# Row of 1/sqrt at a batch's end, sums of absolute weights spread anew, fp32 sums of x for two tiles

**Profile.** One profiled execution on the slowest core, in us unless ns is written; L12 is line 12 of the kernel. 1 busy time (PEld: TensorE's weight loads), 2 busy tenths in 40 slices (PEclk: granted clock), 3 DMA queues, 4 the chain that ended last, 5 costly groups with the idle time before them and its releaser, 6 DMA issues.

```text
span 1385.3 us, 18470 instructions; the slowest of 8 cores (1380.5 to 1385.3 us)
## 1 busy us (share of the span) xinstructions
PE 1239.0 (89%) x6122; PEld 525.8 (38%) x6240; DVE 853.2 (62%) x1536; ACT 756.4 (55%) x1170; POOL 9.0 (1%) x20
## 2 busy tenths in 40 slices
PE   2733787879999999999999999999999999999998
PEld 0211232434344443444344443444344443444443
DVE  3578677777356755576357745676457836666333
ACT  2678965872548544763548453764458363761320
POOL 2000000000000000000000000000000000000000
PEclk8876899989999999999999999999999999999999
DMA  9952773543000210012000110012000210000001
GB/s 163 315 191 66 238 232 107 164 129 90 10 1 8 62 54 0 1 38 85 0 1 9 60 54 1 1 47 76 1 1 24 62 39 0 9 23 31 1 24 38
DMA packets 32781, 85.12 MB, mean 61 GB/s; under 512 B 4016, under 2 KB 4016, under 8 KB 32688
## 3 DMA queue, kind: packets, MB, share of 16 engines
q1 hardware_dynamic: 30384, 79.74, 18.7%
q0 software_dynamic: 2304, 4.20, 2.1%
HBM read 71.34 MB, written 16.78 MB: 64 GB/s over the span
## 4 chain that ended last, share of the span: by engine, by line
PE 74%; ACT 10%; DVE 8%; issue 6%; DMA 2%; SPq 0%; DVEq 0%; ACTq 0%
PE yp L554 29%; PE gp L431 28%; PE gp L319 12%; ACT qi L624 2%; PE pS L458 2%; PE pS L255 1%; DVE acc L607 1%; ACT g_f L441 1%; ACT gp L331 1%; ACT stx L215 1%; ACT stq L217 1%; DVE ln L303 1%; DVE tmp L301 1%; DVE gsq_f L447 1%; DMA lam_pp<-lam 1%
## 5 line engine op out<-in xcount | busy, mean ns | idle before, releaser
L431 PE MATMUL gp<-ln,wfc_f 128*128 128x512 bf16 x1996 | 465.1, 387 | 7.2 <-DVE wfc_f L626 3.0
L554 PE MATMUL yp<-g_f,wp_f 128*128 128x512 bf16 x2007 | 454.0, 381 | 9.1 <-DVE tmp L570 6.8
L441 ACT ACTIVATE g_f<-gp 128x512 bf16<-128x512 f32 x256 | 151.2, 596 | 372.7 <-PE gp L431 369.1
L431 PEld LDWEIGHTS gp<-ln,wfc_f 128*128 128x128 fp8e4 x2048 | 196.9, 99 | 270.7 <-issue 55.4
L554 PEld LDWEIGHTS yp<-g_f,wp_f 128*128 128x128 fp8e4 x2048 | 198.7, 98 | 258.4 <-issue 25.5
L447 DVE TENSOR_TENSOR gsq_f<-g_f 128x512 bf16<-128x512 bf16 x256 | 108.7, 425 | 244.7 <-ACT g_f L441 226.5
L319 PE MATMUL gp<-ln,wr_q 128*128 128x512 bf16 x499 | 128.9, 398 | 19.8 <-DVE ln L303 12.1
L319 PE MATMUL gp<-ln,wi_q 128*128 128x512 bf16 x500 | 121.7, 383 | 7.4 <-DVE t_q L362 6.4
L475 DVE TENSOR_SCALAR g_f<-g_f,lnw_pp 128x512 bf16<-128x512 bf16 x256 | 86.9, 347 | 18.6 <-PE pS L458 18.5
L331 ACT ACTIVATE gp<-gp 128x1024 f32<-128x1024 f32 x64 | 64.4, 1007 | 59.9 <-PE gp L319 59.9
L215 ACT ACTIVATE stx<-xb 128x512 bf16<-128x512 f32 x112 | 69.5, 621 | 25.7 <-DVE xb L385 23.3
(11 more groups left out here) (133 smaller groups left out, 1041.2 us busy)
## 6 DMA issues: line engine op xcount, KB each, us to landing
wp_f<-wp SPq DMA_DIRECT2D x41, 512.0 KB, 5.6
y<-xb SPq DMA_DIRECT2D x64, 256.0 KB, 2.3
xb<-x SPq DMA_DIRECT2D x48, 256.0 KB, 3.1
ln<-wp SPq DMA_DIRECT2D x10, 512.0 KB, 4.8
xb<-x SPq DMA_DIRECT2D x8, 512.0 KB, 7.8
wfc_f<-wfc SPq DMA_DIRECT2D x8, 512.0 KB, 18.5
g_f<-wfc SPq DMA_DIRECT2D x8, 512.0 KB, 18.6
wp_f<-wfc SPq DMA_DIRECT2D x8, 512.0 KB, 18.0
```

What stands on the lines that cost most here:

```text
L431: fn = lambda E, d=d: E.matmul(bank(h % 4), wfc_q[:, h * D + d * 128:h * D + (d + 1) * 128], ch(ln[k % 2], d), start=(d == 0), stop=(d == ...
L441: gelu_tok[(k, h)] = p.op("scalar", lambda E: E.activation(ch(g_sb, h), bank(h % 4), AF.Gelu))
L554: fn = lambda E, kh=kh: E.matmul(pY[b][:, :], wp_q[:, (d * NH + kh) * 128:(d * NH + kh + 1) * 128], ch(g_sb, kh), start=(kh == 0), stop=(k ...
```

**Starting point.**

| what | value |
| --- | --- |
| time, median of 3 runs | 1388.36 us (1388.11 to 1388.54) |
| time of the profiled execution | 1386.89 us |
| span of its slowest core (core 6) | 1385.3 us |
| spans of the eight cores | 1380.5 to 1385.3 us |
| granted TensorE clock, mean of each core | 0.957 to 0.964 |
| PE busy, share of the span | 1239.0 us, 89% |
| DVE busy | 853.2 us, 62% |
| ACT busy | 756.4 us, 55% |
| chain that ended last | PE 74%, ACT 10%, DVE 8%, issue 6%, DMA 2% |

**Reference program.**

```python
x = x + _L0_attn_ref(_layernorm(x), W_r, W_i, lambd)
x = x + _L0_ffn_ref(_layernorm(x), W_fc, ln_w, ln_b, W_proj)
...
# attention: gates, then a linear scan over time
r = sigmoid(x @ W_r.T); i = sigmoid(x @ W_i.T)
log_a = 8 * r * log_sigmoid(lambd); a = exp(log_a)
b = sqrt(max(1 - exp(2 * log_a), 0)) * (i * x)
h[t] = a[t] * h[t-1] + b[t]
...
# ffn; absmean: gamma = mean(|W|) + 1e-6, Wq = sign(W) * min(round(|W / gamma|), 1)
h = gelu(x @ absmean(W_fc).T)
h = layernorm(h, ln_w, ln_b)
y = h @ absmean(W_proj).T
```

**Change tried.**

1. In `feed`, `rows_rs` (Ln and Exp of the LN1 row) is called at n = 15 instead of 13, `rows_b` at 16 instead of 14, and the pieces of the normalization start after 16. n is the fc group h, less 5 in tile 0.
2. The 32 sums of |W_fc| and the 32 of |W_proj| are given to ACT and DVE in another pattern. During tile 0's gates DVE takes 7 pieces instead of 9 and ACT 2 instead of 5; six pieces (9 to 13 and 15) stand between the gates and LN2, with 14 between `rows_var` and `rows_rs`; 16 to 27 follow on ACT and 28 to 31 on DVE. Of the pieces of W_proj DVE takes 12 instead of 16, six of them among the first nine.
3. For tiles 0 and 1 (but for the LN1 of tile 0) the sums of x are taken by fp32 matmuls of x itself with a matrix of 1/32 in fp32, and the bf16 copy of the chunk is not made; `rows_var` is told of the factor 32.

```diff
@@ -208,8 +208,10 @@
         sl = st_n % 2
         st_n += 1
         buf = xb[k % 2]
-        p.wait(copy_on, x_ready, st_use[sl])
-        if copy_on == "vector":
+        p.wait("scalar" if copy_on is None else copy_on, x_ready, st_use[sl])
+        if copy_on is None:
+            t1 = x_ready
+        elif copy_on == "vector":
             t1 = p.op("vector", lambda E: E.tensor_copy(ch(stx, sl), ch(buf, c)))
         else:
             t1 = p.op("scalar", lambda E: E.activation(ch(stx, sl), ch(buf, c), AF.Copy))
@@ -226,16 +228,19 @@
         st_use[sl] = p.op("tensor", lambda E: E.matmul(bQ[:, :], ones_bf[:, :], ch(stq, sl), start=(c == 0), stop=(c == ND - 1)))
         return st_use[sl]
 
-    def stat_pair(preps, c, buf, free):
+    def stat_pair(preps, c, buf, free, direct=None):
+
 
         p.wait("tensor", *preps[c][1:], *preps[c + 1][1:], tok_ones)
         if c == 0:
             p.wait("tensor", *free[0])
         for first, src in ((0, stx), (64, stq)):
             for j in range(2):
-                sl = preps[c + j][0]
-                fn = lambda E, first=first, src=src, j=j, sl=sl: E.matmul(
-                    buf[first + 32 * j:first + 32 * j + 32, :], ones_bf[:, 0:32], ch(src, sl),
+                m, one = ch(src, preps[c + j][0]), ones_bf
+                if first == 0 and direct is not None:
+                    m, one = ch(xb[direct % 2], c + j), ones_f
+                fn = lambda E, first=first, j=j, m=m, one=one: E.matmul(
+                    buf[first + 32 * j:first + 32 * j + 32, :], one[:, 0:32], m,
                     start=(c == 0), stop=(c == ND - 2))
                 if first and j:
                     tk = p.op("tensor", fn)
@@ -255,11 +260,11 @@
         p.quiet("tensor", lambda E: E.matmul(bS[:, :], ones_f[0:64, :], src[0:64, :], start=True, stop=True))
         return p.op("tensor", lambda E: E.matmul(bQ[:, :], ones_f[64:128, :], src[64:128, :], start=True, stop=True))
 
-    def rows_var(tok_stat, bS, bQ, free, n, RS, MB, old):
+    def rows_var(tok_stat, bS, bQ, free, n, RS, MB, old, of_s=1.0):
 
         p.wait("scalar", tok_stat, *old)
-        p.op("scalar", lambda E: E.activation(MB[:, :], bS[:, :], AF.Copy, scale=-1.0 / n))
-        ts = p.op("scalar", lambda E: E.activation(RS[:, :], bS[:, :], AF.Square, scale=1.0 / n))
+        p.op("scalar", lambda E: E.activation(MB[:, :], bS[:, :], AF.Copy, scale=-of_s / n))
+        ts = p.op("scalar", lambda E: E.activation(RS[:, :], bS[:, :], AF.Square, scale=of_s / n))
         free[0] = [ts]
         p.wait("vector", tok_stat, ts)
         tv = p.op("vector", lambda E: E.scalar_tensor_tensor(RS[:, :], bQ[:, :], 1.0 / n, RS[:, :], ALU.mult, ALU.subtract))
@@ -273,8 +278,8 @@
         p.wait("scalar", tk)
         return p.op("scalar", lambda E: E.activation(RS[:, :], RS[:, :], AF.Exp, scale=-0.5))
 
-    def rows_a(tok_stat, bS, bQ, free, n, RS, MB, old):
-        return rows_rs(rows_var(tok_stat, bS, bQ, free, n, RS, MB, old), RS)
+    def rows_a(tok_stat, bS, bQ, free, n, RS, MB, old, of_s=1.0):
+        return rows_rs(rows_var(tok_stat, bS, bQ, free, n, RS, MB, old, of_s), RS)
 
     def table_for(func):
 
@@ -387,13 +392,20 @@
     order = [(k, e) for k in range(NSUP) for e in range(ND)]
     prev2 = {order[i]: order[i - 2] for i in range(2, len(order))}
 
+    def direct(k):
+
+        return k if k < 2 else None
+
+    def of_s(k):
+        return 32.0 if k < 2 else 1.0
+
     def gate_step(k, e, prep2, pe_fill=None, mid=None, copy_on="scalar"):
 
         gates_mm(k, e)
         if pe_fill:
             pe_fill()
         if e in (4, 6):
-            stat_pair(prep2, e - 4, pS, s_free)
+            stat_pair(prep2, e - 4, pS, s_free, direct(k))
         t1 = gates_act_1(k, e)
         if mid:
             mid()
@@ -515,21 +527,21 @@
             if ln1_next is not None:
                 n = h - late
                 if n in (2, 4, 6, 8):
-                    tok_st1 = stat_pair(prep1, n - 2, pY[0], y_free)
+                    tok_st1 = stat_pair(prep1, n - 2, pY[0], y_free, direct(ln1_next))
                 if 0 <= n < ND:
-                    prep1[n] = stat_prep(ln1_next, n, x_tok[(ln1_next, n)])
+                    prep1[n] = stat_prep(ln1_next, n, x_tok[(ln1_next, n)], "scalar" if ln1_next > 1 else None)
                 if n == 9:
                     rows1 = sums_out(tok_st1, pY[0], rs_t, applied)
                 if n == 10:
                     rows1 = sums_mm(rows1, rs_t, pY[0], pY[1], y_free)
                 if n == 11:
-                    rows1 = rows_var(rows1, pY[0], pY[1], y_free, D, rs_t, mb_t, applied)
-                if n == 13:
+                    rows1 = rows_var(rows1, pY[0], pY[1], y_free, D, rs_t, mb_t, applied, of_s(ln1_next))
+                if n == 15:
                     rows1 = rows_rs(rows1, rs_t)
-                if n == 14:
+                if n == 16:
                     rows_b(rows1, rs_t, mb_t)
                     fill = apply_halves(ln1_next, 1)
-                if n > 14 and fill:
+                if n > 16 and fill:
                     for _ in range(-(-len(fill) // (NH - 1 - h))):
                         fill.pop(0)()
         assert not fill
@@ -657,35 +669,40 @@
         fc_abs[h] = abs_act(place(FC_PLACE[h]), fc_tile[h], h, junk)
         act_abs.append(fc_abs[h])
 
-    DURING_GATES = {3: ((0,), (1,)), 4: ((2, 3), (4,)), 5: ((5, 6), (7,)), 6: ((8, 9), (10,)), 7: ((11, 12), (13,))}
+    DURING_GATES = {3: ((0,), ()), 4: ((1,), ()), 5: ((2,), ()), 6: ((3, 4), (7,)), 7: ((5, 6), (8,))}
     prep2 = {}
+    p.wait("scalar", *y_free[0], *y_free[1])
     for e in range(ND):
-        gate_step(0, e, prep2, copy_on="vector")
+        gate_step(0, e, prep2, copy_on=None)
         if e in DURING_GATES:
             on_dve, on_act = DURING_GATES[e]
             for h in on_dve:
                 fc_abs_dve(h)
             for h in on_act:
-                if not act_abs:
-                    p.wait("scalar", *y_free[0], *y_free[1])
                 if act_abs:
                     p.wait("scalar", act_abs[-1])
                 fc_abs_act(h, yp[:, :])
-    stat_pair(prep2, 4, pS, s_free)
-    gate_tail(0, prep2, "vector")
-    st2 = sums_out(stat_pair(prep2, 6, pS, s_free), pS, rs_t, applied)
+    stat_pair(prep2, 4, pS, s_free, 0)
+    gate_tail(0, prep2, None)
+    p.wait("scalar", act_abs[-1])
+    fc_abs_act(9, yp[:, :])
+    for h in (10, 11, 12):
+        fc_abs_dve(h)
+    st2 = sums_out(stat_pair(prep2, 6, pS, s_free, 0), pS, rs_t, applied)
     st2 = sums_mm(st2, rs_t, pS, pQ, s_free)
     p.wait("scalar", act_abs[-1])
-    fc_abs_act(14, yp[:, :])
-    y_free[0] = y_free[1] = [fc_abs[14]]
-    v2 = rows_var(st2, pS, pQ, s_free, D, rs_t, mb_t, applied)
-    r2 = rows_rs(v2, rs_t)
+    fc_abs_act(13, yp[:, :])
+    y_free[0] = y_free[1] = [fc_abs[13]]
+    r2 = rows_var(st2, pS, pQ, s_free, D, rs_t, mb_t, applied, 32.0)
+    p.wait("scalar", x1_tok[(0, 7)])
+    fc_abs_act(14, t_a[:, :])
+    r2 = rows_rs(r2, rs_t)
+    fc_abs_dve(15)
     rows_b(r2, rs_t, mb_t)
     for c in range(ND):
         apply_ln(0, c, 2)
-    p.wait("scalar", x1_tok[(0, 7)])
-    for h in range(15, 28):
-        fc_abs_act(h, (t_a, t_q)[h % 2][:, :])
+    for h in range(16, 28):
+        fc_abs_act(h, (t_a, t_q)[(h + 1) % 2][:, :])
     p.wait("scalar", fc_abs[26], fc_abs[27])
     for h in range(28, NH):
         fc_abs_dve(h)
@@ -708,15 +725,21 @@
             wp_next += 1
 
     wp_n = 0
+    junk_use = []
 
     def wp_abs_next():
         nonlocal wp_n
         i, s = wp_seq[wp_n]
         src = place(f"P{s}")
-        if i >= 8 and wp_n % 3 != 2:
+        if wp_n % 3 != 2 if wp_n < 9 else wp_n % 4 == 3:
+            wp_abs[i] = abs_dve(src, wp_in[i], NH + i)
+        elif i >= 8:
             wp_abs[i] = abs_act(src, wp_in[i], NH + i, src)
         else:
-            wp_abs[i] = abs_dve(src, wp_in[i], NH + i)
+            if len(junk_use) >= 2:
+                p.wait("scalar", junk_use[-2])
+            wp_abs[i] = abs_act(src, wp_in[i], NH + i, (t_a, t_q)[len(junk_use) % 2][:, :])
+            junk_use.append(wp_abs[i])
         p_done[s] = wp_abs[i]
         wp_n += 1
         wp_load()
@@ -868,6 +891,7 @@
 
         prep2 = {}
         out3 = {}
+        p.wait("scalar", *junk_use[-2:])
 
         def fill_0():
             feed_rest(0)
@@ -886,15 +910,15 @@
             weights_step(1)
 
         table_for(AF.Exp)
-        gate_step(1, 0, prep2, fill_0, mid_0)
-        gate_step(1, 1, prep2, fill_1, mid_1)
+        gate_step(1, 0, prep2, fill_0, mid_0, None)
+        gate_step(1, 1, prep2, fill_1, mid_1, None)
         for e in range(2, ND):
             def fill():
                 half(0, e - 2)
                 if e in CW_AT:
                     out3["cw"] = cw_mm(*range(*CW_AT[e]))
 
-            gate_step(1, e, prep2, fill, lambda: weights_step(e))
+            gate_step(1, e, prep2, fill, lambda: weights_step(e), None)
             if e in CW_AT:
```

(8 more changed lines are left out.)

**Outcome.** Run time went down by 0.58%.

The changed kernel takes 1380.14 us (median of 4 runs, 1378.92 to 1382.26); the kernel before, beside it, takes 1388.45 us. The ratio is 0.9942, 95% interval 0.9924 to 0.9959: faster by 8.3 us, a third of the 24 us forecast. The range of 1355 to 1373 us does not hold it. The profiled execution has a span of 1377.5 us on its slowest core (core 7; before it was core 6, 1385.3 us).

The account below looks back on a forecast made before the run. TensorE was taken to bound the kernel from about 310 us on, ACT and DVE before. The terms -17 - 3 - 4 - 2 + 2 = -24 gave 1364 us, range 1355 to 1373, faster at 0.95.

Parts of the forecast that it names:

- the largest term: Feeds from about 310 us on: making the row behind gelu 15 removes all six TensorE waits, 13.9 us, plus low clock: -17.
- The step that failed: Same feeds: sums have their inputs, the next come four groups later, four PSUM banks cover ACT's 4.0 us; six waits go.
- the other terms: Outside the -17: feed end -3, quantization stage -4, tile 0's gates -2, tile 1's gates 0, fp32 sums +2.
- The clock: Behind the waits in the feeds: about 3 us of low clock would go too, counted in the -17.
- Tile 0's gates: Gates of tile 0: lose pieces and copies on DVE but get longer sums behind, -2 us.
- the quantization stage: Bound by ACT before 310 us: loses eight copies of 0.62 us and some early sums, -4 us.
- the end of tile 0's feed: Bound by DVE: six absolute sums leave it from group 20 on (7 us), normalization two groups later costs part: -3.
- Tile 1's gates: Gates of tile 1: the copies run while DVE scans, off the path, so dropping them gives 0.
- the fp32 sums: Twelve pairs of fp32 sums, 1.19 us per matmul of 512 columns, cost where TensorE bounds or a row waits: +2.
- The strongest way to end slower: fp32 pairs don't overlap and hold up fc groups, wait only moves to next sums: +12 x 1 us, 1394 us; slower 0.02.

**Why the prediction was wrong.**

**The cause of the outcome.** The kernel got faster by 8.3 us mainly because the sums of absolute W_proj were spread anew between ACT and DVE in tile 0's feed, with six fewer on DVE at its end: with that spread alone put back as before, the changed kernel took 1387.16 us, 7.0 us more, which is the kernel before (1388.45 us) but for about 1.3 us. That rest is not shown piece by piece: undoing the fp32 sums, with the bf16 copies back, cost 1.3 us and undoing the move of the row 0.5, neither clear of the scatter, and no experiment undoes the new spread of the sums of absolute W_fc. The kernel did not get faster by the 24 us forecast because the largest term, 17 us from moving the row of 1/sqrt behind gelu 15 (the gelu of fc group 15), came to nothing: with the row, its product and the start of the next tile's normalization put back to groups 13 and 14, the changed kernel took 1380.61 us against 1380.14.

**The step that failed.** The forecast saw that ACT's 4.0 us for the row made TensorE wait 2.31 us at the sums of groups 12 to 15, and said that, with the row two groups later, the sums at hand have their inputs, the next ones come four groups later, and four PSUM banks cover ACT's 4.0 us, so that all six waits would go. The first half was right: those sums no longer wait, and no fc group waits for a bank. The second half looked at ACT and TensorE alone. The sums of four groups need the squares, which DVE makes, and DVE gets a backlog of its own from the same excursion: it stands idle 4.0 us, and then has to square gelu 16 to 19 while the product with the row (`mb_t`) and the pieces of the next tile's normalization, which were moved along with the row, stand between them in program order at two pieces of 0.69 us a group. The square of gelu 19 ended at 531.84 us though its gelu started at 528.08, and the sums over groups 16 to 19 waited 2.27 us. Six waits of 13.9 us in all became six of 13.6 us.

**What shows it.** With the pieces of the normalization started behind the square of gelu 19 and nothing else changed, the waits fell to 1.2 us in all and the kernel took 1362.75 us, 17.4 us less than the changed kernel, and 1.3 us from the 1364 us that had been forecast for the change. So the price of the waits, clock included, was right at 17 us; wrong was that moving the row, with the pieces right behind it, would bring it in. (That the total is so near is partly luck: the other terms, forecast at 7 us, came to 8.3.) With the pieces equally late but the row back at group 13 the kernel took 1380.93 us, with waits of 2.3 us at the sums over groups 12 to 15 again: in this kernel both delays, ACT's 4.0 us and DVE's backlog, must be kept away from a batch's end, and one alone gives nothing. Whether the product with the row, which stands ahead of the square of gelu 15 there, adds to that wait was not tried; it can be at most 0.6 us of the 2.3.

**The clock.** The forecast put about 3 us on low clock behind the waits. Where the waits stay, it stays: in the changed kernel, in the window from 378 to 382 us behind one of them, the granted clock is 0.65 of full speed, part of the window at 1.2 and part at 2.4 GHz; with the waits gone the same window holds 1.00. Of the 17.4 us, 12.4 are waits. The low clock is the rest: two windows at 0.93 and 0.65 lose 0.07 x 4 + 0.35 x 4 = 1.7 us, a loss of that size stands behind three of the six waits of the changed kernel's slowest core (5.1 us), and none behind any wait with the pieces late, where every window of 4 us in the feeds is at 1.00. It adds up: from the first fc matmul of tile 1 to the last of tile 7 the changed kernel takes 982.4 us (333.15 to 1315.52) and the one with late pieces 965.0 (332.94 to 1297.96), 17.4 us less, against 12.4 + 5.1 = 17.5. Four cores of the changed kernel have three such losses and four have two; in the kernel before it is one to three, two on most cores (3.4 us), so the 3 us of the forecast were a fair price. Why the clock falls behind some of the waits and not behind others of the same length stays open.

**Tile 0's gates, forecast -2: -2.1 us** in the traces. The number held. Of the reasons given (pieces and copies taken from DVE, longer sums behind) the copies are not one: with them back this stage took 82.05 us (38.33 to 120.38) against 82.28. What is left is the new spread of the sums of absolute W_fc, which was not tested by itself. The next two terms also held in sum: the quantization stage and the end of tile 0's feed were put at -4 and -3, and together they came to -6.4 us. Their sizes were not as forecast: putting back the spread of the W_proj sums costs 7.0 us, for early and late sums together, and putting back the bf16 copies 2.0 us from the gates of tile 0 to W_proj's quantization. The two are not independent: with the old spread and no copies the stage is as long as before (101.8 against 102.0 us, medians over eight cores), so leaving out the copies brings something only beside the new spread.

**Tile 1's gates and the fp32 sums, forecast 0 and +2: +1.9 us.** The step argued that the copies there run on ACT while DVE scans and so cost nothing, and that fp32 sums cost something where TensorE bounds. With the copies and bf16 sums back, this stage took 117.02 us instead of 118.59, so leaving out the copies and taking fp32 sums cost 1.6 us together there; the two were not separated. The whole kernel with the copies and bf16 sums back took 1381.41 us: the gain and the price of the fp32 sums cannot be told from zero in the time. The 1.19 us that the forecast took for an fp32 matmul stood at half clock (granted 0.50 from 97 to 99 us) and is of another shape; at full clock a pair of the new sums takes 1.05 us.

**The strongest way to end slower** had two halves: the wait only moves to the next sums, and fp32 pairs that do not overlap hold up the fc groups. The first came true, at the same size of 2.3 us; the second, at 12 us, did not. The forecast gave the first half too little weight: the mechanism stood in the text with the 2% of a slower end, but it could as well come true within a faster one, and then the time is 24 - 17 = 7 us less, where it was measured 8.3.

**What to carry to other kernels.**

When a detour of one engine is moved away from a deadline, follow the work through every engine that feeds the deadline: the engine that starved during the detour has a backlog behind it, and filler placed right there in program order turns the backlog into the same wait at the next deadline. Here a detour just behind a batch's end paid only when its follow-up work was kept back until the next batch's last input was made. And an engine at 19.8 of 20 us beside one at 6.7 us showed where to spread: that one line of the change gave most of the gain.

**What the runs showed of the hardware.**

In tile 2's feed of the changed kernel a switch of ACT's function table took 1.3 us with nothing hidden around it: gelu 15 runs to 521.12 us, the load from 521.14 for 1.28 us, and Ln starts at 522.44; back again, the load from 523.90 for 1.28 us and gelu 16 at 525.19. The Trainium skill, page "ScalarE: Activation LUTs", section "What ACT_TABLE_LOAD costs", gives 1283 ns for the load, with which the trace agrees, and a drain of about 1380 ns beside it for every switch, which this trace does not show; the measurement decides here. By the page the detour for the row would last about 6.7 us by estimate (two switches of 2.66 us, and Ln and Exp), where the trace has 4.05 us.

The fp32 sums of x run side by side in their strips. At full clock two fp32 matmuls of 128x32 by 512 columns start together with the two of the squares and are each recorded as two pieces of about 0.6 us, against one piece of 0.39 us for bf16:

```profile
61.85 0.62 PE L242 MATMUL pS<-xb,ones_f 128*32 128x512 f32 x2 [1.77 <-ACT stq L219]
...
61.87 0.39 PE L242 MATMUL pS<-stq,ones_bf 128*32 128x512 bf16 x2
62.28 0.62 PE L242 MATMUL pS<-xb,ones_f 128*32 128x512 f32 x2
```

From 61.85 to 62.90 us the pair takes 1.05 us. The Trainium skill, page "TensorEngine Tiling (Array Packing)", section "Key Properties", says that tiles of the array work independently and in parallel; the trace agrees, as the four start within 0.02 us.
